# Graph buffers under the last parts of W2, ordered by when they come free

## The edit

The buffers of the graph stage get new places. `low`, the area of the low halves, into which W2 is loaded, now holds four of the x buffers, both pairs of transposed x and the high half of g, in the order in which they come free; `high` holds the rest. SyncE issues the loads of the last parts at other points, the last two once the last `rel` product is done. The last two steps of the graph loop are taken out of it and written by themselves on ScalarE, VectorE, GpSimd and TensorE: GpSimd issues the first two gathers ahead of a step's powers and scatters, its last powers are split in two, VectorE does the last residual ahead of slot 0's rows, and in slots 0 and 1 the splits and the router's steps stand in another order. Some small tiles move to other areas (`margin`, `row`, `order_no`, `spare_row`), and the scratch `squares` lies on `rel_sq`, for the last batch on `xn2`. The arithmetic is as before.

```diff
@@ -248,35 +250,45 @@
         ones_bf = kept(2, BF16)
 
 
+
         SPLIT = 3
-        small = Area(down_at + DOWN + SPLIT * EACH, DOWN - SPLIT * EACH)
+        low = Area(down_at + DOWN + SPLIT * EACH, DOWN - SPLIT * EACH)
+        high = Area(down_at + SPLIT * EACH, DOWN - SPLIT * EACH)
         XR = 5
-        x_in = small("x_in", [P, XR, NT, PITCH])
-        g_lo = small("g_lo", [P, DC, NODES], F32R)
-        rel = small("rel", [P, NT, NODES])
-        rel_sq = small("rel_sq", [P, NT, NODES])
-        v = small("v", [P, NT, DX])
-        sq_sum = small("sq_sum", [P, NODES])
-        large = Area(down_at + SPLIT * EACH, DOWN - SPLIT * EACH)
-        xt_hi, xt_lo = [], []
-        for q in range(2):
-            xt_hi.append(large(f"xt_hi{q}", [P, DC, NODES], F32R))
-            xt_lo.append(large(f"xt_lo{q}", [P, DC, NODES], F32R))
-        g_hi = large("g_hi", [P, DC, NODES], F32R)
-        x1 = large("x1", [P, 2, NT, PITCH])
-        xn2 = large("xn2", [P, 2, NT, D])
-        packed = Packed("packed", large.at, (large.end - large.at) // 4)
+
+        def low_and_high(name, area, q):
+            return area(f"{name}_hi{q}", [P, DC, NODES], F32R), area(f"{name}_lo{q}", [P, DC, NODES], F32R)
+
+        def x_buffer(area, q):
+            return area(f"x_in{q}", [P, NT, PITCH])
+
+        x_in = [x_buffer(low, 0), x_buffer(low, 1)]
+        xt = [low_and_high("xt", low, 0)]
+        x_in += [x_buffer(low, 2), x_buffer(low, 3)]
+        xt.append(low_and_high("xt", low, 1))
+        xt_hi, xt_lo = [hi for hi, lo in xt], [lo for hi, lo in xt]
+        g_hi = low("g_hi", [P, DC, NODES], F32R)
+        g_lo = high("g_lo", [P, DC, NODES], F32R)
+        rel = high("rel", [P, NT, NODES])
+        v = high("v", [P, NT, DX])
+        rel_sq_at = high.at
+        rel_sq = high("rel_sq", [P, NT, NODES])
+        squares = Area(rel_sq_at, D * 2)("squares", [P, D], BF16)
+        sq_sum = high("sq_sum", [P, NODES])
+        x_in.append(x_buffer(high, 4))
+        x1 = [high("x1_0", [P, NT, PITCH])]
+        xn2 = [high("xn2_0", [P, NT, D])]
+        packed = Packed("packed", high.at, 72)
+        high.at += 72 * 4
+        x1.append(high("x1_1", [P, NT, PITCH]))
+        xn2.append(high("xn2_1", [P, NT, D]))
         part1 = packed(NT * 6).rearrange("p (t n) -> p t n", t=NT)
-        squares = packed(D, BF16)
         means = packed(2 * 2 * NT * 2).rearrange("p (q t n) -> p q t n", q=2, n=2)
         pow_in = packed(2 * 3 * NT).rearrange("p (q n) -> p q n", q=2)
         pow_out = packed(2 * 3 * NT).rearrange("p (q n) -> p q n", q=2)
         half = packed(3 * NT)
         inv_var, shift2 = packed(NT), packed(NT)
-        margin = packed(GT)
-        row = packed(TOP_K * GT).rearrange("p (k t) -> p k t", k=TOP_K)
-        ones_col, spare_row = packed(1), packed(1)
-        bg_sb, order_no = packed(E), packed(E)
+        ones_col, bg_sb = packed(1), packed(E)
 
 
         area = Area(first_byte + 2 * UP - 16384, 16384)
...
                 if k == LAST_STEP - 3:
                     wait(sp, x1_ready, NT * (BATCHES - 3))
                     load_down(SPLIT)
+                if k == LAST_STEP - 2:
+                    sp.wait_ge(rel_done, BATCHES - 1)
+                    load_down(SPLIT + 1)
                 if k == LAST_STEP - 1:
                     wait(sp, x1_ready, NT * (BATCHES - 1))
-                    load_down(SPLIT + 1)
-                if k == LAST_STEP:
-                    sp.wait_ge(rel_done, BATCHES)
                     load_down(SPLIT + 2)
-                    sp.wait_ge(mix_done, BATCHES)
-                    sp.wait_ge(relsq_ready, NT * BATCHES)
-                    sp.wait_ge(sqsum_ready, BATCHES)
-                    load_down(SPLIT + 3)
-                    sp.wait_ge(norm_done, BATCHES)
-                    load_down(SPLIT + 4)
                 b = k - 4
                 if is_batch(b):
                     wait(sp, xn2_ready, NT * (b + 1))
-                    sp.dma_start(batch_rows(token_rows, b), xn2[:, b % 2]).then_inc(xn2_stored[b % 2], 16)
+                    sp.dma_start(batch_rows(token_rows, b), xn2[b % 2][:, :, :]).then_inc(xn2_stored[b % 2], 16)
+                if k == LAST_STEP - 1:
+                    sp.wait_ge(rel_done, BATCHES)
+                    load_down(SPLIT + 3)
+                    load_down(SPLIT + 4)
             assert loaded == loads
             b = BATCHES - 1
             sp.wait_ge(xn2_ready, NT * BATCHES)
-            sp.dma_start(batch_rows(token_rows, b), xn2[:, b % 2]).then_inc(xn2_stored[b % 2], 16)
...
-            def powers(k):
-                if is_batch(k - 2):
-                    wait(pool, normsq_ready, k - 1)
-                    pool.tensor_tensor(pow_out[:, k % 2, 0:NT], pow_in[:, k % 2, 0:NT], half[:, 0:NT],
-                                       ALU.pow).then_inc(norminv_ready, 1)
+            def norm_power(k):
+                wait(pool, normsq_ready, k - 1)
+                pool.tensor_tensor(pow_out[:, k % 2, 0:NT], pow_in[:, k % 2, 0:NT], half[:, 0:NT],
+                                   ALU.pow).then_inc(norminv_ready, 1)
+
+            def var_power(k):
                 wait(pool, var_ready, k + 1)
                 pool.tensor_tensor(pow_out[:, k % 2, NT:], pow_in[:, k % 2, NT:], half[:, NT:],
                                    ALU.pow).then_inc(pow_ready, 1)
@@ -657,15 +668,7 @@
                     for i in range(part * each // 2, (part + 1) * each // 2):
                         store_entry(g, j * each + i)
 
-            for k in range(LAST_STEP):
-                store_group(k, 0)
-                if k == 0:
-                    pool.wait_ge(iotas_made, 7)
-                    pool.wait_ge(consts_made, 7)
-                powers(k)
-                store_group(k, 1)
-                if k == ROUTE + EARLY * GROUP + 4:
-                    name_slots(SA, 0, range(EARLY))
+            for k in range(LAST_STEP - 1):
                 if k == LAST_STEP - 2:
                     for q in range(2):
                         pool.wait_ge(xn2_stored[q], EARLY_BATCHES // 2 * 16)
@@ -674,10 +677,35 @@
                     pool.wait_ge(g_done, BATCHES)
                     gather(Index(0))
                     gather(Index(1))
+                if k < LAST_STEP - 2:
+                    store_group(k, 0)
+                if k == 0:
+                    pool.wait_ge(iotas_made, 7)
+                    pool.wait_ge(consts_made, 7)
+                if is_batch(k - 2):
+                    norm_power(k)
+                var_power(k)
+                if k == LAST_STEP - 2:
+                    store_group(k, 0)
+                store_group(k, 1)
+                if k == ROUTE + EARLY * GROUP + 4:
+                    name_slots(SA, 0, range(EARLY))
+
+            def second_power(k):
+                wait(pool, var_ready, k + 1)
+                pool.tensor_tensor(pow_out[:, k % 2, 2 * NT:], pow_in[:, k % 2, 2 * NT:], half[:, 2 * NT:],
+                                   ALU.pow).then_inc(pow_ready, 1)
+
+            k = LAST_STEP - 1
+            second_power(k)
+            store_group(k, 0)
+            norm_power(k)
             gather(Index(2))
-            powers(LAST_STEP)
-            store_group(LAST_STEP, 0)
-            store_group(LAST_STEP, 1)
+            k = LAST_STEP
+            second_power(k)
+            store_group(k - 1, 1)
+            store_group(k, 0)
+            store_group(k, 1)
             pool.wait_ge(byslot_done, 1)
             pool.iota(slot_free[:, :], [[1, SLOTS]], base=0, channel_multiplier=0,
                       allow_small_or_imprecise_dtypes=True).then_inc(slotfree_made, 1)
...
                                        scale=inv_var[:, t:t + 1]).then_inc(v_ready, 1)
-                if k == LAST_STEP - 1:
-                    transposed(Index(0))
-                    act.wait_ge(rel_done, BATCHES - 1)
-                    split_down(SPLIT)
-                    entries(GROUPS - 2)
+
+            b = BATCHES - 1
+            variance2(b - 1, squares[:, :])
+            normalize2(b - 2)
+            relation_squares(b + 2)
+            for i in pieces_of(b + 2):
+                split_piece(i)
+            norm_squares(b + 2)
+            normalize2(b - 1)
+            entries(GROUPS - 2)
+            transposed(Index(0))
+            act.wait_ge(mix_done, BATCHES)
+            split_down(SPLIT)
+            wait(act, xn2_stored[b % 2], 16 * (b // 2))
+            variance2(b, xn2[b % 2][:, 0, :])
 
             def expert_step(s, late):
                 d = s - 1
@@ -826,22 +872,25 @@
                 if (s + 1).within(SLOTS):
                     transposed(s + 1)
                 if s.is_step(0):
-                    act.wait_ge(rel_done, BATCHES)
+                    act.wait_ge(sqsum_ready, BATCHES)
                     split_down(SPLIT + 1)
                     normalize2(BATCHES - 1)
-                    for q in range(2):
-                        act.wait_ge(x1_stored[q], BATCHES // 2 * 16)
```

(152 more changed lines are left out.)

4 lines of the change are left out of this document (2 added, 2 removed).

## The program it belongs to

```python
# GNN: x is [32, 256, 256] (batches, nodes, D), adj is [256, 256] of 0 and 1
x = x + gnn(layernorm(x))
    q, k, v = x @ Wq.T, x @ Wk.T, x @ Wv.T
    rel = adj.T * (q @ k.T)                       # per batch, 256 x 256
    rel = rel / norm(rel, axis=2, keepdims=True)
    return rel @ v
# FFN with experts: 8192 tokens, 8 experts, 2 of them per token, HIDDEN = 512
x = x + ffn(layernorm(x))
    logits = xt @ Wg + bg
    top_vals, top_idx = top_k(logits, 2); gate_w = softmax(top_vals) at top_idx
    for each expert e:
        h = silu(xt @ W1[e]) * (xt @ W3[e])
        y = y + gate_w[:, e] * (h @ W2[e])
    return y
```

## The kernel as it stood

| | before |
|---|---|
| time, median of 3 | 942.9 us |
| profiled execution | 941.95 us, span 940.2 us |
| PE busy | 898.6 us (96%) |
| POOL busy | 548.3 us (58%) |
| DVE / ACT busy | 474.3 us (50%) / 465.4 us (49%) |
| chain that ended last | PE 85%, DMA 5%, POOL 3%, issue 3%, DVE 2%, ACT 2% |
| table scatter (L599, POOL) | 96, mean 1004 ns |

### Profiler output for the unedited kernel

How to read it: one execution, slowest core, us unless ns; L and a number is a source line. 1 busy time by engine, 2 the same in 40 slices (tenths; PEclk the granted TensorE clock), 3 DMA queues, 4 the chain that set the end, 5 groups by cost and what they waited for, 6 DMA issues and landing times.

```text
span 940.2 us, 21437 instructions
## 1 busy us (share of the span) xinstructions
PE 898.6 (96%) x5830; PEld 810.6 (86%) x5831; DVE 474.3 (50%) x1443; ACT 465.4 (49%) x1101; POOL 548.3 (58%) x488
## 2 busy tenths in 40 slices
PE   7999999999749999999999999999999999999994
PEld 6999999899638888888888888888888888888883
DVE  4788888887555444444443343343334344334331
ACT  3788888787644434343344443334343434434341
POOL 2234888878835677776655555555555555555542
PEclk9999999999879999999999999999999999999998
DMA  8673777664543455544433333332333333333331
GB/s 292 215 252 117 108 110 120 101 117 97 116 92 52 51 56 54 56 56 51 59 56 56 56 56 55 51 56 50 56 56 56 50 56 55 52 55 56 56 51 22
DMA packets 66829, 75.85 MB, mean 81 GB/s; under 512 B 10967, under 2 KB 58199, under 8 KB 66784
## 3 DMA queue, kind: packets, MB, share of 16 engines
q0 software_dynamic: 30160, 35.69, 26.8%
q1 hardware_dynamic: 36624, 39.61, 17.8%
HBM read 39.87 MB, written 35.40 MB: 80 GB/s over the span
## 4 chain that ended last, share of the span: by engine, by line
PE 85%; DMA 5%; POOL 3%; issue 3%; DVE 2%; ACT 2%; POOLq 0%; DVEq 0%; ACTq 0%
PE bank_r L1315 23%; PE bank_g L1315 22%; PE bank_x L1315 19%; PE bank_v L1455 6%; PE bank_m L1398 4%; PE bank_v L1315 4%; PE bank_v L1438 3%; DMA out<-y,kept 2%; POOL table L599 2%; PE bank_x L1348 1%; DMA xg<-tokens,kept 1%; DMA table<-kept,kept 1%; PE bank_m L1404 1%; POOL packed L647 1%; POOL packed L650 0%
## 5 line engine op out<-in xcount | busy, mean ns | idle before, releaser
L640 POOL DMA_INDIRECT out<-y,kept x135 | 214.9, 1592 | 185.6 <-DMA out<-y,kept 68.8
L1263 DVE TENSOR_TENSOR ht_lo<-bank_v,ht_hi 128x512 fp32r<-128x512 f32 x135 | 93.4, 692 | 209.2 <-ACT ht_hi L821 209.2
L630 POOL DMA_INDIRECT xg<-tokens,kept x135 | 134.7, 998 | 95.4 <-issue 57.8
L1267 DVE TENSOR_TENSOR h<-bank_g,h 128x512 f32<-128x512 f32 x135 | 93.4, 692 | 179.1 <-PE bank_g L1315 177.4
L1315 PE MATMUL bank_r<-w_hi,ht_hi 128*128 x540 | 164.3, 304 | 11.0 <-DVE w_lo L883 9.5
L1315 PE MATMUL bank_r<-w_hi,ht_lo 128*128 x540 | 153.3, 284 | 0.0
L1315 PE MATMUL bank_r<-w_lo,ht_hi 128*128 x540 | 153.1, 283 | 0.0
L848 ACT ACTIVATE y<-bank_r,kept 128x256 f32<-128x256 f32 x135 | 64.0, 474 | 171.3 <-PE bank_r L1315 97.4
L825 ACT ACTIVATE h<-bank_x 128x512 f32<-128x512 f32 x135 | 80.7, 598 | 91.1 <-PE bank_x L1315 91.1
L1315 PE MATMUL bank_x<-up_hi,xgt_hi 128*128 x270 | 118.0, 437 | 1.0 <-DVE xgt_lo L1134 1.0
L753 ACT CAST xgt_hi<-bank_v 128x256 fp32r<-128x256 f32 x135 | 50.5, 374 | 136.5 <-PE bank_v L1438 136.5
(11 more groups left out here) (168 smaller groups left out, 1904.6 us busy)
## 6 DMA issues: line engine op xcount, KB each, us to landing
x_in<-in_x SPq DMA_DIRECT2D x32, 256.0 KB, 5.7
up_raw<-in_w SPq DMA_DIRECT2D x16, 512.0 KB, 5.4
out<-x SPq DMA_DIRECT2D x32, 256.0 KB
tokens<-xn SPq DMA_DIRECT2D x32, 256.0 KB
w_raw<-in_w SPq DMA_DIRECT2D x8, 512.0 KB, 6.0
xg<-tokens,kept POOLq DMA_INDIRECT x135
out<-y,kept POOLq DMA_INDIRECT x135, 3.8
table<-kept,kept POOLq DMA_INDIRECT x96, 5.5
```

Source lines behind the costliest of these rows:

```text
L630: pool.indirect_dma_start(xg[:, q, :], None, tokens_dram[0:rows, :], bass.IndirectOffsetOnAxis(gather_id[:, s.place(4):s.place(4) + 1], 0)) \
L640: pool.indirect_dma_start(out[:, :], bass.IndirectOffsetOnAxis(scatter_id[:, s.place(4):s.place(4) + 1], 0), y[:, q, :], None, compute_op= ...
L1263: dve.tensor_tensor(ht_lo[:, :, :], ht_ps, ht_hi[:, :, :], ALU.subtract).then_inc(htlo_ready, 1)
L1267: dve.tensor_tensor(h[:, :], up3_ps[:, :], h[:, :], ALU.mult).then_inc(h_ready, 1)
```

## Measured

New time over old: 0.9965, so close to no change.

The changed kernel takes 939.87 us (median of 20 runs), the kernel before 942.92 us (20 runs): a ratio of 0.9965, 95% interval 0.9952 to 0.9978, so about 3 us faster. The profiled execution after took 940.4 us, with a span of 938.7 us. Single executions of both kernels differ by several us (before 940.05 to 946.14 us, after 937.19 to 946.36 us), so one trace stands beside another only with care.

What follows compares the result with a forecast made beforehand. TensorE's dense run, bound by DVE's last W2 split: 275.4 + 0.7 - 1.6 - 1.6 - 1.6 = 271.3 us, about 4.1 us earlier and all kept, giving 938.8 us, range 934.0 to 942.5 us.

Steps and rivals of the forecast that it cites:

- The path: TensorE is busy without a break from about 280 us, so the end moves one for one with the first slots' free running.
- DVE's work sets the last split: Ahead of the first down product, DVE's work up to the last W2 split is the limit; it ended at 275.4 us before.
- The early loads: SyncE's last W2 loads start when the last relation is done, some 10 us earlier, off the path to the last split.
- the route's last stage: On DVE in the first slots, this stage of about 1.6 us moves behind the last splits, which end that much earlier.
- The second 1.6 us wait of DVE: DVE's wait ahead of the last splits as ScalarE reaches the parts one after the other; 1.6 us, lost with the change.
- A cost that was under-sized: Slot 0 starts about 0.7 us later: a split power of 1 us more, and its rows behind the residual on DVE.
- The scatters: DVE's 1.58 us wait for table scatters ahead of the last two splits goes behind them, taking 1.6 us off.

## Afterwards

### Why the prediction was right, and where its steps missed

It forecast 938.8 us, 4.1 us less than before, by an earlier end of the hole in which TensorE waits for the last part of W2; the median fell by 3.05 us, to 939.87 us. The main cause is ScalarE, which copies the high half of each part before DVE can form the low half: in the trace before it waited 4.87 us for a token store that SyncE had issued behind three W2 loads, and then did the last group's entries between the last two parts, 6 and 7. The change takes both out of the way. ScalarE's wait and the store before it, in the trace before:

```profile
256.89 2.12 SPq L556 DMA_DIRECT2D tokens<-xn  x1
...
270.24 1.04 ACT L719 CAST w_hi<-w_raw 128x1024 fp32r<-128x1024 f32 x1 [4.87 <-DMA tokens<-xn]
...
271.41 1.28 ACT L748 ACT_TABLE_LOAD   x1
...
273.05 1.04 ACT L719 CAST w_hi<-w_raw 128x1024 fp32r<-128x1024 f32 x1
```

Times below are in part distances: from SyncE's store of batch 29, just ahead of the rewritten steps, to DVE's gated product of slot 2, the third slot, one trace each.

- **The path was right.** TensorE works without a break from 400 to 900 us in both traces (499.78 and 499.54 us), so only the start of the dense run counts. The distance is 43.4 us after the change, 46.5 and 49.3 us in two traces of the kernel before. That DVE's work sets the last split was right too: after the change DVE works without a wait from slot 0's gated product to the end of the last low half, 11.89 us (261.75 to 273.64 us) where the trace before has 16.47 us (258.88 to 275.35 us).
- **The early loads: right, and one of the two main pieces.** The last loads leave 8.0 us earlier, counted from the store of batch 29, where some 10 us were estimated. With the W2 loads alone put back to their late places the changed kernel took 0.9986 of the time before instead of 0.9965, and the distance was 46.65 us again. ScalarE then waits 5.23 us for part 6, until 271.60 us, while the DMA engines are busy for 0.99 of the window from 260 to 270 us; with early loads it splits part 6 at 267.69 us with no wait, and the share is 0.25. What it waits for is a token store that SyncE had issued behind three W2 loads, where the prediction had the loads themselves. The Trainium skill, DMA: Bandwidth & Descriptors, section Queues, rings and completion order, says that on each DMA engine "descriptors are consumed in ring order"; the trace fits that: ScalarE is released 14.6 us after the store was issued at 256.96 us. With DVE's order in slots 0 and 1 as before, early loads are worth 1.73 us of distance, and 1.57 us with the entries between the splits too; by the first down product 1.83 and 2.43 us. In times the loads' share is not sharp: 0.0021, 0.0010 and 0.0007 of the time before in the three pairs of kernels, with intervals that overlap.
- **The step that failed: the route's last stage, put at 1.6 us that are all kept.** It does move behind the last split, where it takes 1.2 us (273.55 to 274.77 us). With DVE's order in slots 0 and 1 put back alone the first down product came 0.94 us later, yet the distance was the same, 43.38 us, and the kernel took 0.9957 of the time before, no more than changed. The clock made up for it: from that product to slot 2's gated product the granted clock was 0.75 in the mean, with the changed order 0.65.
- **A term not named.** The second 1.6 us wait of DVE was put down to ScalarE reaching the parts one after the other. What stood between the two splits there was the last group's entries, with a table load of 1.28 us for their sigmoid; the change moves them to slot 2. Putting them back costs 1.65 and 1.81 us of distance in two pairs of runs, as much as late loads do beside DVE's old order. With early loads the entries also wait 4.31 us for table scatters, so the scatters held ScalarE and not only DVE. The Trainium skill, ScalarE: Activation LUTs, section What ACT_TABLE_LOAD costs, gives about 1283 ns for the load, which the 1.28 us agree with; the drain of about 1380 ns that it adds is not seen, as the sigmoid starts 0.01 us behind the load (272.31 + 1.28 to 273.60 us, in a kernel with the entries between the splits).
- **A cost that was under-sized.** Slot 0 was put about 0.7 us later. It starts at 256.23 us instead of 253.53 us, 1.27 us later counted from the store of batch 29, since DVE forms its rows behind the last residual, and that waits 2.75 us for its power. (In the second trace of the kernel before slot 0 starts later than after the change, 19.02 against 18.33 us from that store.) With the rows put ahead of the residual the kernel took 0.9912 of the time before in six runs (936.8 us on that chip, where the kernel before took 945.6 us), slot 0 started 2.04 us sooner, and the distance fell to 40.34 us. So the new order gives back some 3 us of distance, as much as the whole gain.
- **The scatters: the wait is gone, its price was partly luck.** DVE waits 0 us for them at 274.53 us, 1.58 us before. But in the trace before that wait ended at 270.89 us and the high half of part 6 only at 271.28 us, so without it DVE would have stood for ScalarE until then; in the second trace it ended 0.8 us behind that high half (277.30 against 276.51 us). The terms came near the total although ScalarE stood behind both of DVE's waits.
- **Not foreseen, and not settled.** With late loads and the old slot orders of DVE and ScalarE the kernel is still 0.9978; with GpSimd's old order too it is 1.0002, and the new areas alone in the kernel before give 1.002. So the gathers ahead of the scatters (with the powers' new places) may carry about 2 us. They do take TensorE's wait for the first rows away (5.01 us with GpSimd's old order, none with the new; 4.9 and 6.8 us in two traces of the kernel before). But slot 0 then waits for the last residual, so its start hardly moved, and the intervals overlap: a gain by them is not shown.

### What to carry to other kernels

Arrange buffers under a late load by when they come free, and issue the load at that moment: part of the gain here was that the loads no longer stood ahead of the stores that release the next step. The new places alone gained nothing (1.002 of the time before); what they are good for is the earlier load. When an engine must do two things and one of them waits for a slow producer, put the other one into that wait; here one line exchanged on DVE gave 3.0 us of distance, as much as the whole rearrangement. Look for table loads between two steps of a critical chain on ScalarE: here one of 1.28 us, with the entries around it, cost 1.65 and 1.81 us.

### What the runs showed of the hardware

The same kernel's hole differed by 3.3 us between two traces (39.12 and 42.46 us from the store of batch 29 to the first down product), and waits for transfers took most of that: TensorE's wait for the first gathered rows was 4.93 and 6.8 us, ScalarE's wait for the token store 4.87 and 6.22 us. With 256 KB of tokens to store behind three loads of 512 KB each, ScalarE was released 14.6 us after the issue of the store; the loads themselves had landed within 13.0 us of theirs.

After the hole, TensorE's granted clock rose at different times. In the changed kernel it worked without a break from 273.98 us and had 0.50, the lower of the two levels (1.2 of 2.4 GHz), until 278.98 us, and 1.00 from 279.98 us on; with DVE's old order it did so from 277.35 us and had 0.50 until 280.35 us and 1.00 from 281.35 us on. So 0.94 us of a later first down product were made up by slot 2.
